# Two residual rows, an earlier x1 inverse, and weight splits in pieces, in a linear-attention and expert kernel

## The diff under test

`res` gets two rows, taken by the parity of the tile, and the wait for the readers of the old row is for the tile two back. On VectorE `x1_inverse` and `x1_shift` of the last tile but one move from behind the mask products to ahead of them. The split of the shared expert's weights is done in four pieces of 256 columns, one in each of four steps, on ScalarE (now ahead of the key rows and logits of the step) and on GpSimd; the first of the three starts two steps earlier. The subtraction `split_lo` of the experts' gate and up weights and that of the down weights of each routed tile, `split_down_lo`, are done on VectorE in four instructions of 256 columns each, with one signal after the last.

```diff
@@ -179,7 +179,7 @@
             inv_den = at("inv_den", [HEADS])
             inv_rows = at("inv_rows", [C])
             attnT = at("attnT", [2, halves, P])
-            res = at("res", [C + E])
+            res = at("res", [2, C + E])
             ln_stats = at("ln_stats", [6])
             ln_moments = at("ln_moments", [2])
             ln_std = at("ln_std", [1])
...
@@ -327,7 +327,8 @@
         single_pairs = range(SECOND_GROUP[1], pairs)
 
 
-        split_step = (12, 14, 24)
+        split_step = (10, 14, 24)
+        QUARTERS = CHUNK // C
         load_at = {step - 2: j for j, step in enumerate(chunk_step) if j > 1}
 
         def v_heads(b, heads):
...
@@ -518,15 +519,19 @@
                 pool.tensor_tensor(xb_sb[:, b, C:], x_logits(b), bo_sb[:, C:], ALU.add)
                 pool.tensor_tensor(xb_sb[:, b, 0:C], x_sb[:, b, :], bo_sb[:, 0:C], ALU.add).then_inc(xb_done, 1)
 
-            def split_shared_lo(which):
+            def split_shared_lo(which, q):
+                part = slice(q * C, (q + 1) * C)
+                pool.wait_ge(quarter_done, which * QUARTERS + q + 1)
                 if which < 2:
-                    pool.wait_ge(hi_done, which + 1)
-                    pool.tensor_tensor(shared_lo[:, which, :], shared_raw[:, which, :], shared_hi[:, which, :].bitcast(F32),
-                                       ALU.subtract).then_inc(lo_done, 1)
+                    lo = pool.tensor_tensor(shared_lo[:, which, part], shared_raw[:, which, part],
+                                            shared_hi[:, which, part].bitcast(F32), ALU.subtract)
+                    if q == QUARTERS - 1:
+                        lo.then_inc(lo_done, 1)
                 else:
-                    pool.wait_ge(down_hi_done, 1)
-                    pool.tensor_tensor(down_lo[:, :], down_raw[:, :], down_hi[:, :].bitcast(F32),
-                                       ALU.subtract).then_inc(down_lo_done, 1)
+                    lo = pool.tensor_tensor(down_lo[:, part], down_raw[:, part], down_hi[:, part].bitcast(F32),
+                                            ALU.subtract)
+                    if q == QUARTERS - 1:
+                        lo.then_inc(down_lo_done, 1)
 
             def products(t):
                 i, b = t.index, t.parity
...
@@ -549,8 +554,8 @@
                 if not near(-1):
                     residual_input(now)
                 for which in range(3):
-                    if now.index == split_step[which]:
-                        split_shared_lo(which)
+                    if 0 <= now.index - split_step[which] < QUARTERS:
+                        split_shared_lo(which, now.index - split_step[which])
 
             low_x(Tile(0, 0))
             low_x(Tile(0, 1))
...
@@ -1022,12 +1027,12 @@
             def make_logits(t):
                 i = t.index
                 act.wait_ge(ln_inv_done, i + 1)
-                act.activation(logits[:, i, :], res[:, C:], ACT.Copy, scale=ln_inv[:, :]).then_inc(logit_done, 1)
+                act.activation(logits[:, i, :], res[:, t.parity, C:], ACT.Copy, scale=ln_inv[:, :]).then_inc(logit_done, 1)
 
             def make_x1(t):
                 i = t.index
                 act.wait_ge(ln_shift_done, i + 1)
-                act.activation(x1_row(t)[:, 0:C], res[:, 0:C], ACT.Identity, scale=ln_inv[:, :],
+                act.activation(x1_row(t)[:, 0:C], res[:, t.parity, 0:C], ACT.Identity, scale=ln_inv[:, :],
                                bias=ln_shift[:, i:i + 1]).then_inc(x1_done, 1)
 
             def copy_out_rows():
...
@@ -1056,13 +1061,14 @@
                 src = (second_gate_ps if i == 1 else fourth_gate_ps if i == 3 else gate_ps) if isinstance(i, int) else gate_ps
                 act.activation(h_sb[:, :], src, ACT.Silu).then_inc(silu_done, 1)
 
-            def split_shared_hi(which):
+            def split_shared_hi(which, q):
+                part = slice(q * C, (q + 1) * C)
                 if which < 2:
                     act.wait_ge(gu_loaded, 16)
-                    act.activation(shared_hi[:, which, :], shared_raw[:, which, :], ACT.Copy).then_inc(hi_done, 1)
+                    act.activation(shared_hi[:, which, part], shared_raw[:, which, part], ACT.Copy).then_inc(quarter_done, 1)
                 else:
                     act.wait_ge(down_loaded, 16 * (E + 1))
-                    act.activation(down_hi[:, :], down_raw[:, :], ACT.Copy).then_inc(down_hi_done, 1)
+                    act.activation(down_hi[:, part], down_raw[:, part], ACT.Copy).then_inc(quarter_done, 1)
 
             def split_x_hi(t):
                 i, b = t.index, t.parity
...
@@ -1080,6 +1086,9 @@
                     copy_v(after)
                 if third:
                     split_x_hi(third)
+                for which in range(3):
+                    if 0 <= now.index - split_step[which] + 1 < QUARTERS:
+                        split_shared_hi(which, now.index - split_step[which] + 1)
                 if second:
                     key_rows(after)
                 if now.index == 0:
...
@@ -1102,9 +1111,6 @@
                     put_bias(third)
                 if last:
                     x1_std(last)
-                for which in range(3):
-                    if now.index == split_step[which] - 1:
-                        split_shared_hi(which)
 
             act.wait_ge(eps_set, 1)
             act.activation(ln_std[:, :], eps_ln[:, :], ACT.Sqrt)
...
@@ -1285,9 +1291,12 @@
         def _(dve):
             def split_lo(j):
                 which, e = CHUNKS[j]
-                dve.wait_ge(hi_done, j + 3)
-                dve.tensor_tensor(expert_words(which, LOW, e), raw_words(which, e), expert_words(which, HIGH, e).bitcast(F32),
-                                  ALU.subtract).then_inc(lo_done, 1)
+                dve.wait_ge(hi_done, j + 1)
+                for q in range(QUARTERS):
+                    part = slice(q * C, (q + 1) * C)
+                    lo = dve.tensor_tensor(expert_words(which, LOW, e)[:, part], raw_words(which, e)[:, part],
+                                           expert_words(which, HIGH, e).bitcast(F32)[:, part], ALU.subtract)
+                lo.then_inc(lo_done, 1)
 
             def qk_stats(t):
                 i = t.index
...
@@ -1367,15 +1376,15 @@
                 if not isinstance(i, int) or i + 2 < tiles:
                     dve.wait_ge(v_mm, i + 3)
                 dve.wait_ge(xb_done, i + 1)
-                wait(dve, x1_done, i)
-                wait(dve, logit_done, i)
-                dve.tensor_tensor(res[:, :], wo_ps, xb_sb[:, b, :], ALU.add).then_inc(res_done, 1)
+                wait(dve, x1_done, i - 1)
+                wait(dve, logit_done, i - 1)
+                dve.tensor_tensor(res[:, b, :], wo_ps, xb_sb[:, b, :], ALU.add).then_inc(res_done, 1)
 
             def x1_stats(t):
                 i = t.index
                 dve.wait_ge(res_done, i + 1)
                 wait(dve, ln_aggr_done, i)
-                dve.bn_stats(ln_stats[:, :], res[:, 0:C]).then_inc(ln_stats_done, 1)
+                dve.bn_stats(ln_stats[:, :], res[:, t.parity, 0:C]).then_inc(ln_stats_done, 1)
 
             def x1_moments(t):
                 if isinstance(t.index, int):
...
@@ -1417,18 +1426,16 @@
                     add_state(last, 0)
                     den_inverses(last)
                     add_state(last, 1)
+                if before_last:
+                    x1_inverse(before_last)
+                    x1_shift(before_last)
                 mask(now, 0)
                 if last:
                     attn_out(last)
                 mask(now, 1)
                 if second:
                     qk_stats(second)
-                if before_last:
-                    x1_inverse(before_last)
-                if second:
                     qk_moments(second)
-                if before_last:
-                    x1_shift(before_last)
                 if last:
                     residual(last)
                 if second:
...
@@ -1601,8 +1608,11 @@
                     e = dve.value_load(expert_i[0:1, bass.ds(m, 1)], min_val=0, max_val=E - 1)
                     words_of_expert = down_sb[:, bass.ds(e, 1), :].rearrange("p e n -> p (e n)")
                 dve.wait_ge(part_hi_done, m + 1)
-                dve.tensor_tensor(down_lo[:, :], words_of_expert, down_hi[:, :].bitcast(F32),
-                                  ALU.subtract).then_inc(part_lo_done, 1)
+                for q in range(QUARTERS):
+                    part = slice(q * C, (q + 1) * C)
+                    lo = dve.tensor_tensor(down_lo[:, part], words_of_expert[:, part], down_hi[:, part].bitcast(F32),
+                                           ALU.subtract)
+                lo.then_inc(part_lo_done, 1)
 
             def routed_step(now, after):
                 hidden(now)
```

(6 more changed lines are left out.)

## The program it belongs to

```python
def kern(x, gamma, beta):                 # also per row of 256
    xn = (x - x.mean(-1)) / (std(x, ddof=1) + 1e-6)
    return square(gamma * xn + beta)
q, k, v = split(x @ Wqkv + bqkv, 3)       # each [T, 256]
kerq, kerk = kern(q, gamma_q, beta_q), kern(k, gamma_k, beta_k)
# 16 heads of 16 features:
kv  = cumsum(einsum('bhtf,bhtg->bhtfg', kerk, v))
out = einsum('bhtf,bhtfg->bhtg', kerq, kv)
Z   = 1 / (einsum('bhtf,bhtf->bht', kerq, cumsum(kerk)) + 1e-6)
x1  = layernorm(x + (out * Z) @ Wo + bo)
probs = sigmoid(x1 @ router_w.T + routing_bias)      # 8 experts
w     = top-2 of probs, divided by their sum
ffn_e = (silu(x1 @ gate_e.T) * (x1 @ up_e.T)) @ down_e.T   # inner size 512
out   = layernorm(x1 + ffn_shared + sum_e w_e * ffn_e)
```

## The kernel as it stood

| | before |
|---|---|
| time, median of 3 runs | 835.18 us (833.53 to 835.19) |
| profiled execution: own time, span | 838.73 us, 837.0 us |
| TensorE products (PE) busy | 779.0 us, 93% |
| VectorE (DVE) busy | 597.3 us, 71% |
| ScalarE (ACT) busy | 476.4 us, 57% |
| GpSimd (POOL) busy | 406.7 us, 49% |

### Its profile

The page is one execution under the profiler, slowest core; times in us unless marked ns, Lnnn a source line. Parts: engine busy times, 40 slices in busy tenths (PEclk is TensorE's granted clock), DMA queues, the critical chain, the costliest instruction groups (busy, mean ns, idle before and its releaser), DMA issues.

```text
span 837.0 us, 20966 instructions
## 1 busy us (share of the span) xinstructions
PE 779.0 (93%) x6510; PEld 635.8 (76%) x6510; DVE 597.3 (71%) x1482; ACT 476.4 (57%) x1023; POOL 406.7 (49%) x583
## 2 busy tenths in 40 slices
PE   7899998999999998999979999999999999999981
PEld 6666666666666677888868888888888888888870
DVE  5688888788888877766547676666676667766665
ACT  5567676676757463554425655565555655555534
POOL 6546566665665303788714444444444444443305
PEclk9899999999999999999989999999999999999997
DMA  4544321212210113775513333333333323333365
GB/s 127 183 186 177 121 78 56 61 51 68 75 40 20 53 48 103 230 222 191 173 64 72 62 53 52 53 62 53 51 52 57 58 44 60 53 51 52 70 208 201
DMA packets 54870, 77.25 MB, mean 92 GB/s; under 512 B 6784, under 2 KB 47872, under 8 KB 53632
## 3 DMA queue, kind: packets, MB, share of 16 engines
q1 hardware_dynamic: 35296, 45.37, 17.0%
q0 software_dynamic: 13296, 17.87, 12.7%
q10 hardware_dynamic: 6192, 12.85, 5.3%
HBM read 39.41 MB, written 36.66 MB: 91 GB/s over the span
## 4 chain that ended last, share of the span: by engine, by line
PE 40%; POOL 24%; issue 18%; DMA 7%; DVE 5%; ACT 4%; POOLq 0%; ACTq 0%; SPq 0%; DVEq 0%
PE psum L796 19%; PE psum L890 11%; POOL slot_rows L577 9%; DMA in_sb<-slot_rows 4%; PE psum L871 3%; POOL q_pair L506 3%; POOL prod L535 2%; POOL k_affine L497 2%; PE psum L781 2%; POOL xT_lo L490 2%; POOL xb_sb L519 2%; POOL sum_rows L614 2%; PE psum L648 1%; POOL k_affine L499 1%; DVE f_stats L1700 1%
## 5 line engine op out<-in xcount | busy, mean ns | idle before, releaser
L1604 DVE TENSOR_TENSOR down_lo<-down_sb,down_hi 128x1024 fp32r<-128x1024 f32 x71 | 87.0, 1226 | 85.3 <-ACT down_hi L1184 85.3
L890 PE MATMUL psum<-down_hi,hT_hi 128*128 128x256 f32 x412 | 125.6, 305 | 3.0 <-DVE hT_lo L1403 3.0
L614 POOL DMA_INDIRECT sum_rows<-y_sb,back_index x71 | 111.8, 1574 | 23.0 <-issue 23.0
L1184 ACT ACTIVATE down_hi<-down_sb 128x1024 fp32r x71 | 75.2, 1059 | 75.1 <-PE psum L890 75.1
L890 PE MATMUL psum<-down_hi,hT_lo 128*128 128x256 f32 x412 | 115.5, 280 | 0.0
L890 PE MATMUL psum<-down_lo,hT_hi 128*128 128x256 f32 x412 | 115.3, 280 | 0.0
L570 POOL TENSOR_TENSOR turn<-ones 128x1 f32<-128x1 f32 x71 | 22.9, 323 | 182.0 <-ACT y_sb L1194 167.3
L1050 ACT ACTIVATE in_hi<-psum 128x256 fp32r<-128x256 f32 x103 | 39.6, 384 | 110.9 <-PE psum L781 110.9
L1410 DVE TENSOR_TENSOR h_sb<-psum,h_sb 128x512 f32<-128x512 f32 x103 | 71.1, 691 | 24.3 <-PE psum L796 16.4
L796 PE MATMUL psum<-up_all,in_hi 128*128 x284 | 88.0, 391 | 0.0
L1403 DVE TENSOR_TENSOR hT_lo<-psum,hT_hi 128x512 fp32r<-128x512 f32 x103 | 70.7, 686 | 21.5 <-ACT hT_hi L1173 21.4
(11 more groups left out here) (214 smaller groups left out, 2035.9 us busy)
## 6 DMA issues: line engine op xcount, KB each, us to landing
slot_rows<-zero_rows SPq DMA_DIRECT2D x8, 1174.5 KB, 5.5
in_sb<-slot_rows SPq DMA_DIRECT2D x71, 130.5 KB, 2.6
xT_sb<-xT SPq DMA_DIRECT2D x32, 128.0 KB, 3.6
x_sb<-x SPq DMA_DIRECT2D x32, 128.0 KB, 2.3
down_sb<-ffn_w SPq DMA_DIRECT2D x8, 512.0 KB, 4.1
gate_raw<-ffn_w ACTq DMA_DIRECT2D x8, 512.0 KB, 4.2
up_raw<-ffn_w ACTq DMA_DIRECT2D x8, 512.0 KB, 4.1
own_sb<-sum_rows SPq DMA_DIRECT2D x16, 256.0 KB, 5.6
```

What stands on the lines that cost most here:

```text
L614: pool.indirect_dma_start(out=sum_rows, in_=y_sb[:, b, :], in_offset=None, out_offset=bass.IndirectOffsetOnAxis(ap=back_index[:, m % 4:m % ...
L890: mm = pe.matmul(y_ps(i, t.parity == 0), h_part[:, m, :], w[:, m * C:(m + 1) * C], start=m == 0 and n == 0, stop=m == inner - 1 and n == l ...
L1184: act.activation(down_hi[:, :], words_of_expert, ACT.Copy).then_inc(part_hi_done, 1)
L1604: dve.tensor_tensor(down_lo[:, :], words_of_expert, down_hi[:, :].bitcast(F32), ALU.subtract).then_inc(part_lo_done, 1)
```

## On the chip

Run time went down by 1.6%.

The changed kernel takes 820.67 us (819.16 to 824.17) beside 834.87 us before (833.53 to 835.19): a ratio of 0.9839, 95% interval 0.9802 to 0.9876, 14 us less. The profiled executions differ by more, a span of 817.3 us beside 837.0 us, because the one of the kernel before (838.73 us) was slower than the four runs and the one of the changed kernel (819.16 us) was its fastest. The traces show where those 19.7 us lie, and some 5 us of them are the choice of executions.

The account below looks back on a forecast made before the run. The prediction took TensorE as nearly the limit of the attention loop and the chain through VectorE's subtraction as that of the routed loop. It summed 835.2 - 10 (attention, 9 and 1) + 16 (routed) to about 841 us, range 828 to 853.

Parts of the forecast that it names:

- What held the attention loop: Attention loop: VectorE's residual waits 0.86 us until ScalarE has read the old row; two rows and an earlier inverse remove it.
- The ceiling: Attention loop: TensorE's idle time, 5.3% of roughly 265 us, allows 14 us of gain at most; 9 us expected.
- The shared weights in pieces: Attention loop: splits in four pieces no longer block GpSimd for one long stretch in three steps, 1 us gained.
- The mechanism: Routed loop: the down weights' subtraction is on the path from copy to down products, so every added nanosecond lengthens the tile.
- the price of a tile: Routed loop: four pieces of the subtraction add 0.15 to 0.3 us a tile, taken as 0.22 us.
- The term of the sum: Routed loop: with 0.22 us a tile for the subtraction in pieces, 71 tiles lose 16 us.

## Looking back

### Why the prediction was wrong

It said 841 us, 6 us slower; the kernel takes 820.67 us beside 834.87 us, 14 us faster.

The main cause of the gain is the x1 inverse ahead of the mask products: with it alone, one residual row and no pieces, the kernel took 813.8 us beside 834.83 us (ratio 0.9758, 0.9722 to 0.9795). In the kernel before, ScalarE had waited 1.34 us in a step for that inverse:

```profile
223.26 0.30 ACT L1025 ACTIVATE routing<-res,ln_inv 128x8 f32<-128x8 f32 x1 [1.34 <-DVE ln_inv L1387]
```

In its program order the logits, x1, the key features and the std of the next tile stood behind. With the inverse early, the step fell from 8.36 to 7.6 us. The other parts of the change together cost 6.9 us on top of it (820.67 against 813.8 us). In the traces of these two kernels, 5.2 us apart, the changed one is 1.35 us longer in the attention loop, 5.5 us shorter from there to the routed tiles (132.1 against 137.6 us), 8.7 us longer in the routed tiles (361.1 against 352.4 us) and 0.7 us longer behind them.

- *What held the attention loop.* The prediction named the residual's wait for the single row and took two rows and the early inverse as one cure. Two rows alone took 834.43 us beside 834.83 us: the residual's wait of 0.86 us went, and VectorE waited 1.04 us for ScalarE's std instead. The single row was a symptom; the row was read late because the inverse came late.
- *The ceiling, the step with the largest miss.* The prediction took TensorE's busy time, 94 to 95% of the loop, as work that must be done, so that 14 us at most could be had, and counted on 9. The attention loop became 21.4 us shorter in the traces, and the early inverse alone brought 21 us. In one step before (215.99 to 224.35 us) TensorE was busy 8.00 of 8.36 us; in one after (196.69 to 204.30 us) the whole step is 7.61 us, with the same products and a granted clock of 1.00 in both. Up to the last residual the same 3438 products kept it busy for 275.5 us before and 264.1 us after. So the busy time of the products contained stretches that shrink when inputs come earlier. It can also grow: in the routed loop 2089 recorded products kept TensorE busy for 340.65 of 346 us before and 2088 for 352.74 of 354 us after, which is how the sum over the span stayed at 779 us. The weight loads of the attention loop stayed at 196.8 and 196.5 us, 68% of the stretch from 150 to 200 us before and 74% after; they left room where the products seemed to leave next to none. The Trainium skill, "Perfetto Trace Analysis", section "Identifying the Most-Contended Engine", says that matmul busy share is no good measure of how near TensorE is to its limit, and names the busy share of the weight loads as one of two to use instead; this trace agrees, with a step 9% shorter in a loop where TensorE had been busy 94 to 95%.
- *The shared weights in pieces.* The prediction gave these splits 1 us of gain. The three stretches of 2.4 us on GpSimd became pieces of 0.74 us, but the first piece of the down weights now stands ahead of the key rows and logits on ScalarE and waits 5.04 us for a load, which makes one step 5.2 us longer. With the whole change the attention loop ends 1.35 us later than with the early inverse alone. So the other steps became some 4 us shorter in sum (an estimate, 5.2 less 1.35): with the early inverse alone the residual still waited 1.11 to 1.59 us for the single row in four steps, and those waits are gone. Whether the second row or the pieces took them away was not tried apart.
- *The experts' subtraction in pieces.* The prediction left this term out of its sum. It is worth 6 us: with that subtraction in one instruction the changed kernel took 826.76 us instead of 820.67 us. A send of GpSimd that starts early in the whole subtraction takes 1.9 to 2.0 us instead of 0.97 us; the sends of the last rows end later, and in that run TensorE waits 4.4 us at the first routed tile, which it does not in the changed kernel. The rest of the 6 us lies behind this wait: there TensorE's granted clock is 0.50 (the 1.2 GHz level) for 4.3 us, from 405.2 to about 409.5 us, and 1.00 at the same place in the changed kernel; half of the 4.3 us, 2.1 us, is an estimate of what that costs. The chain that ended last in the profile before had the sends at 9% of the span and the loads of the sent rows at 4%; after, TensorE is 72% of the chain, these loads are 2%, and the sends are not among its costliest lines.
- *The routed subtraction in pieces.* The mechanism was right and the price of a tile too: 0.22 us predicted, 1.43 against 1.22 us measured, and the tile went from 4.87 to 5.07 us. The term of the sum was too large, 16 us against 7.5 us (with the subtraction whole the changed kernel took 813.14 us). The traces give 352.7 us for 71 tiles before and 361.1 us after, 4.97 and 5.09 us a tile: before, 0.10 us a tile was already lost in tiles that lasted 5.1 to 6.4 us, where the rows of the next tile were loaded late. In that loop TensorE stood 5.1 us for those loads before and 1.1 us after. That the longer tile hides part of the late loads would fit this, but is not shown: with the subtraction whole, the one traced execution of the changed kernel, its fastest, had few late tiles and took 348.3 us for the 71, so that the pieces cost 12.8 us there.

What stays open: the changed kernel without the routed pieces (813.14 us) is hardly faster than the early inverse alone (813.8 us), although the experts' pieces bring 6 us and the attention loop gives back only 1.35 us of that. Its one trace, of its fastest execution (806.32 us), does not show where its other executions spend 7 us more. The undivided routed loop itself took 352.7, 352.4, 348.7 and 348.3 us in the four traces that have it, with more or fewer late loads.

### What to carry to other kernels

When an instruction waits for a buffer, follow its reader back before adding a buffer: here the reader waited for a two-instruction result that a busy engine computed late in its order. Moving that was worth 21 us, while the second buffer alone was worth nothing (834.43 us beside 834.83 us). Don't take TensorE's busy time as a floor of a loop; look at its weight loads and at which waits close the loop. Cutting an instruction into pieces cost about 0.07 us for each further piece on VectorE here (1.43 against 1.22 us for four), and paid only where another engine was held up by the long one and the chain that ended last ran through that engine. A piece that is put earlier in an engine's order can meet a load that has not landed, as the 5.04 us here.

### What the runs showed of the hardware

GpSimd's indirect sends were held up by VectorE's undivided subtraction of 1024 columns with both inputs in SBUF. Alone a send took 0.97 us. In the kernel before, each of the 16 sends that started inside such a subtraction (1.22 us) ended 0.83 to 0.85 us after it, so that one that started 0.15 us into it took 1.90 us; a send already under way when the subtraction started kept its 0.97 us. In the changed kernel, beside four subtractions of 256 columns, which together took 1.42 to 1.47 us, a send took 0.97 to 1.19 us. The mean of 52 sends fell from 1208 to 988 ns. The Trainium skill, "SBUF — State Buffer", section "Who interferes with whom", says that a VectorE instruction with two SBUF inputs contends with a GpSimd instruction that reads SBUF, and it also tells of a probe in which a `tensor_tensor` did not stall a DMA; the sends take their positions from SBUF, and here they were held up, by up to 1.0 us. That a shared port is the reason is what the Trainium skill states there; the runs show that a send waits for the end of the one subtraction instruction in which it starts, and that shorter instructions make this wait shorter.

In the kernel before, TensorE's granted clock was 0.50, the 1.2 GHz level, behind its wait of 4.32 us at the first routed tile, from 426.2 to about 432 us; there products of 256 columns started 0.21 us apart instead of 0.12 us. In the changed kernel, without the wait, it was 1.00 at that place.
